# Four groups of products of zeros between the pair products of the first two tiles

### Which function is being tuned?

```python
e = jnp.stack([tbl_0[ids[:, 0]], tbl_1[ids[:, 1]], ...], axis=1)
T = jnp.concatenate([dense[:, None, :], embs], axis=1)
Z = jnp.einsum('bnd,bmd->bnm', T, T)
iu0, iu1 = jnp.triu_indices(N, k=1)
...
h = jnp.concatenate([z, r_dense], axis=1)
h = jnp.maximum(h @ W_top1 + b_top1, 0.0)
h = jnp.maximum(h @ W_top2 + b_top2, 0.0)
y = h @ W_top3
```

### What was edited?

After the first step of pair products of tile 0, after its third, and ahead of the first and the second step of tile 1, TensorE multiplies a 128 x 128 block of zeros by itself four times, into a PSUM bank that nothing uses in that stretch. Nothing reads the results, and no other engine waits for them. The function `step` puts its pair into ORDER; the other engines have no entry for FILL and pass it by.

```diff
+FILL_UP = 4
...
+FILL = "fill"
...
-    gram(0, 0, 1), turn(), gram(0, 2, 3)
-    gram(1, 0, 1), step(PAIRS, 0), gram(1, 2), layer1(0, 0), gram(1, 3), layer1(0, 1)
+    gram(0, 0), step(FILL, 0), gram(0, 1), turn(), gram(0, 2), step(FILL, 1), gram(0, 3)
+    step(FILL, 2), gram(1, 0), step(FILL, 3), gram(1, 1), step(PAIRS, 0), gram(1, 2), layer1(0, 0), gram(1, 3), layer1(0, 1)
...
+            def fill(_):
+
+                for _ in range(FILL_UP):
+                    nc.tensor.matmul(found[1][:, 0, 0:P], zeros[:, :], zeros[:, :], start=True, stop=True)
+
...
-            do = {LOOKUP: lookup, DENSE: turn_dense, PAIRS: turn_pairs, SCORE: score}
+            do = {LOOKUP: lookup, DENSE: turn_dense, FILL: fill, PAIRS: turn_pairs, SCORE: score}
```

### What did one profiled run look like?

One profiled execution on the slowest core, in us unless ns is written; L12 is line 12 of the kernel. 1 busy time (PEld: TensorE's weight loads), 2 busy tenths in 40 slices (PEclk: granted clock), 3 DMA queues, 4 the chain that ended last, 5 costly groups with the idle time before them and its releaser, 6 DMA issues. The chain is left out here.

```text
span 114.7 us, 3513 instructions
## 1 busy us (share of the span) xinstructions
PE 99.1 (86%) x1516; PEld 84.9 (74%) x1516; DVE 57.9 (50%) x153; ACT 48.3 (42%) x82; POOL 65.5 (57%) x73
## 2 busy tenths in 40 slices
PE   6997898999999999399896399989989599777992
PEld 6993545888888887388785389979978399666981
DVE  5218789999999999970043510422102700316111
ACT  5041547898687854912431120463224323223120
POOL 3777777777777777777776777777771000000000
PEclk9999999999999999999999755999999958999999
DMA  0465997997879789971221222121121000000000
GB/s 19 119 245 141 374 384 223 305 249 200 271 274 189 233 245 276 243 228 47 61 59 51 53 67 51 46 69 51 46 66 37 0 0 0 6 6 0 6 3 1
DMA packets 6969, 14.18 MB, mean 124 GB/s; under 512 B 1839, under 2 KB 2863, under 8 KB 6953
## 3 DMA queue, kind: packets, MB, share of 16 engines
q1 hardware_dynamic: 4760, 9.69, 27.7%
q0 software_dynamic: 2048, 4.20, 13.5%
q10 hardware_dynamic: 144, 0.05, 0.2%
HBM read 13.94 MB, written 0.00 MB: 122 GB/s over the span
## 5 line engine op out<-in xcount | busy, mean ns | idle before, releaser
L302 POOL DMA_INDIRECT rows<-tbl,index x64 | 64.4, 1007 | 20.2 <-issue 19.2
L477 DVE TENSOR_SCALAR one_hot<-wanted_chunk 128x512 fp32r<-128x512 f32 x80 | 30.6, 439 | 4.0 <-ACT wanted_chunk L547 3.9
L329 PE MATMUL found<-one_hot,table_hi 128*128 128x512 f32 x80 | 23.0, 420 | 2.2 <-DVE one_hot L477 2.0
L329 PE MATMUL found<-one_hot,table_lo 128*128 128x512 f32 x80 | 19.9, 391 | 0.0
L329 PEld LDWEIGHTS found<-one_hot,table_hi 128*128 128x128 f32 x80 | 14.4, 188 | 7.4 <-DVE one_hot L477 3.9
L367 PE MATMUL gram<-items_t 128*32 128x26 f32 x1024 | 13.2, 198 | 5.0 <-issue 4.9
L329 PEld LDWEIGHTS found<-one_hot,table_lo 128*128 128x128 f32 x80 | 15.0, 188 | 3.2
L367 PEld LDWEIGHTS gram<-items_t 128*32 128x32 f32 x1024 | 11.6, 114 | 7.3 <-issue 6.6
L475 DVE TENSOR_TENSOR table_lo<-table,table_hi 128x512 fp32r<-128x512 f32 x20 | 13.6, 679 | 2.3 <-ACT table_hi L555 2.3
L489 DVE COPY pair_by_n<-gram 128x208 f32<-128x208 f32 x8 | 3.0, 373 | 21.6 <-PE gram L367 21.6
L394 PE MATMUL found<-pairs_t,w1p 126*128 126x128 f32 x84 | 13.2, 318 | 0.1
(11 more groups left out here) (42 smaller groups left out, 62.5 us busy)
## 6 DMA issues: line engine op xcount, KB each, us to landing
table<-small_tables SPq DMA_DIRECT2D x10, 512.0 KB, 5.4
wanted<-ids_by_table SPq DMA_DIRECT2D x10, 256.0 KB, 4.4
rows<-tbl,index POOLq DMA_INDIRECT x64, 4.2
w1p<-w_pairs SPq DMA_DIRECT2D x1, 756.0 KB
w2s<-w SPq DMA_DIRECT2D x1, 512.0 KB, 11.5
rows<-dense SPq DMA_DIRECT2D x1, 256.0 KB, 5.8
w1d<-w_dense SPq DMA_DIRECT2D x1, 256.0 KB
index<-ids ACTq DMA_DIRECT2D x1, 52.0 KB, 1.8
```

The source lines that it names most:

```text
L302: pool.indirect_dma_start(rows[:, t, i, :], None, tables[ITEM_TABLE[i]][:, :], bass.IndirectOffsetOnAxis(ap=index[:, t, ITEM_TABLE[i]:ITEM ...
L329: last = nc.tensor.matmul(out_d, part[:, at, c, :], one_hot[:, k % 2, c, :], start=(part is table_hi and c == 0), stop=(part is table_lo a ...
L477: nc.vector.tensor_scalar(one_hot[:, k % 2, c, :], wanted_chunk[:, k % 2, :], float(c), None, ALU.is_equal).then_inc(one_hot_done, 1)
```

### How fast was the old version?

| | us |
|---|---|
| median of 3 runs | 115.59 (114.87 to 117.84) |
| the profiled execution's own time | 116.52 |
| span in the profile | 114.7 |
| TensorE matmul busy | 99.1 (86%) |
| VectorE busy | 57.9 (50%) |
| ScalarE busy | 48.3 (42%) |
| mean granted TensorE clock | 0.955 |

### Faster or slower?

The edit cost 4.4% of the run time.

| | before | after |
|---|---|---|
| median, us | 116.03 (114.87 to 117.84, 4 runs) | 120.92 (119.79 to 121.30, 4 runs) |
| ratio | | 1.044, 95% interval 1.0316 to 1.0565 |
| profiled execution, us | 116.52 | 120.81 |
| its span, us | 114.7 | 119.0 |
| TensorE matmul busy, us | 99.1 | 103.3 |

The change made the kernel slower by 4.4%. Runs of one kernel spread over 1 to 4% here, and the ratios rest on the runs near the fastest one, so medians of all runs stand beside them.

The account below looks back on a forecast made before the run. TensorE was taken to set the order between the lookups and the first layer. Zeros adding 1.0 us less 3.1 us of clock gain make -2.1 us; with 0.3 us given back, 113.8 us, range 111.7 to 116.5 us.

Parts of the forecast that it names:

- The clock would stay up in the first two tiles: From 64 to 72 us, full-size zero products keep the granted clock from falling to about half, saving 3.1 us.
- The zeros would run inside the two stops: Between lookups and first layer, four groups of about 1.0 us each fill idle time of 3.04 us; path grows 1.0 us.
- the two stops: TensorE's idle times of 1.08 and 1.96 us amid pair products, with no releaser but "issue".
- The stops are the supply of instructions: TensorE's 1.08 and 1.96 us idle times amid pair products, 127 product records apart, inferred to be waits for instructions.
- The later waits would give back 0.3 us: Later waits for the engines that pack the pairs take back an estimated 0.3 us of the 2.1 us gain.
- the fall of the clock at 92 us: The later drop of the granted clock to 0.50, left as it is in the forecast.
- The strongest way to the other side: The clock falls all the same; zeros add 1.0 us, giving 116.6 us, or 119.6 us with nothing hidden; no separate chance.

### Why was the prediction wrong?

The prediction said 113.8 us with a range of 111.7 to 116.5 us, and gave "slower by over 2%" a chance of 0.08. The kernel went from 116.03 to 120.92 us.

The main cause lies outside the two tiles that the change touches. The four groups of zeros are 64 more instructions of TensorE (16 products of two weight loads and two matmuls). TensorE's instructions come in blocks of 256: where one of its stops follows another in a dense run, they lie 127 or 128 recorded matmuls, each with a weight load, apart, and each stop ends 1.27 to 1.53 us after the end of a packet of 16 KB on the queue that carries instructions (22 stops in six profiles). All code behind the zeros moved against the ends of the blocks. In the last tile TensorE stopped before for 0.71 us, within a step of 64 pair-product matmuls; after the change it stopped for 1.30 us after 3 matmuls of that step and for 2.19 us another 128 matmuls later. Behind that the granted clock fell from 1.00 to 0.61 and 0.53 (108 to 110 and 110 to 112 us), and the last tile's layers took 1.26 us longer. With the 64 instructions put near the start as small products, and no zeros between the pair products, the kernel took 120.0 us, with the cuts at the same matmuls; with the zeros in place and 192 instructions more near the start, 116.86 us; with 256 instructions near the start and no zeros, 116.0 us. In the profiled executions the last tile, from its first pair product to the end, took 16.3 us before and 20.3 us after the change, and in these three kernels 20.6, 16.7 and 16.2 us.

- **The clock would stay up in the first two tiles.** This held: the granted clock from 64 to 72 us was 0.50 to 0.68 before and 1.00 throughout after. The gain was put at 3.1 us. From the turning of the first tile's pairs to the last step of the second tile's pair products TensorE took 5.63 us before and 4.52 us after, 1.14 us of it a stop, so 2.25 us were gained there. A wait of 0.45 us for VectorE ahead of the second layer went as well. The full gain, some 3.0 us, follows only as a difference: the net cost of the zeros in the next point, less the 0.08 us by which the way from the first pair product to the second layer of the first tile grew (18.66 us before, 18.74 after).
- **The zeros would run inside the two stops, so that the path grows by some 1.0 us.** This step failed. The groups cost about 4.4 us (four times 1.09), near the 4.0 us of the sum, but the stops went from 3.04 us only to 1.77 us (0.63 and 1.14). So the path grew by about 3.1 us, and the gain from the clock was used up. Three of the four groups ran where TensorE did not stop, and the stop of 0.63 us lay within the fourth. That fits the prediction's own reading of the stops, though it is argued from these rows: while TensorE lacks instructions it lacks the zeros too. Zeros that are themselves instructions also bring the end of the next block nearer: the same columns in 16 instructions left one stop of 0.78 us, and the way to the second layer took 17.69 us.
- **The stops are the supply of instructions.** The prediction called this an inference, and the packets bear it out. But it was used only where the zeros stand. That a program longer by 64 instructions meets the blocks elsewhere from there on was put at nothing in the sum, without a reason. This is the step that made the kernel slower: what it left out measured 3.93 us in the last tile, 2.67 us of it the stops and 1.26 us the layers behind them.
- **The later waits would give back 0.3 us, and the fall of the clock at 92 us would stay.** The fall stayed, 0.50 from 92 to 94 us. No loss to later waits is seen: from the second layer of the first tile to the first pair product of the last it took 22.84 us before and 22.65 us after.
- **The strongest way to the other side.** The prediction gave 119.6 us for the case that the clock falls all the same and nothing of the zeros is hidden. The time is near that by luck: the clock did not fall there, and the first two tiles were slower by 0.08 us only.

What stays open: after a shift by a whole block (256 instructions near the start) one execution stopped for 2.26 us in the first tile, where the kernel before did not stop; what decides when a block is asked for was not shown. The clock fell in the last tile in the two profiles with a stop of about 2 us there, and in none of the other four; the stop was not tried apart from the shift. By the medians the 64 instructions alone account for 3.5 of the 4.9 us, though the last tile of the profiles shows the whole; a smaller part for the zeros themselves is not excluded, as with 256 more instructions ahead of the last tile the kernel took 116.86 us with the zeros and 116.00 us without.

### What carries over to other kernels?

Count the instructions that a change adds to an engine, not only their time: behind the change all code meets the blocks of instructions elsewhere, and dense runs of short instructions far away can gain or lose microseconds (here 3.9 us in a tile that the change does not touch). An idle time on "issue" in the middle of a run, at distances of a fixed number of instructions, is the sign of it. Filling work for the clock is better made of few long instructions: with the same zeros in 16 instructions and not 64 the way from the first pair product to the first tile's second layer took 17.69 us and not 18.74 us, in one profiled execution of each. The kernels as a whole, 115.84 and 120.92 us, do not compare the two forms alone: the 64-instruction zeros with the ends of the blocks put elsewhere gave 116.86 us.

### What was not expected of the hardware?

Where TensorE stopped for its instructions block after block, a block of 256 took 3.3 to 4.2 us from one stop's end to the next, of which the packet of 16 KB takes 0.9 to 1.4 us, while 128 pair-product matmuls with their weight loads run in 1.3 to 1.8 us. Before the change TensorE ran its first 221 such matmuls, with four others among them, without a stop and then stopped again after 127 more; so here it ran such short products at full pace for less than two blocks. By the place of the blocks' ends alone the same kernel shifted by 64 instructions took 120.0 us and shifted by 256 took 116.0 us.
